# Cross attention with high and low keys as two tiles on 128 partitions, and scores as three split products on alternating 64-row halves

**Profile.** How to read it: one execution, slowest core, us unless ns; L and a number is a source line. 1 busy time by engine, 2 the same in 40 slices (tenths; PEclk the granted TensorE clock), 3 DMA queues, 4 the chain that set the end, 5 groups by cost and what they waited for, 6 DMA issues and landing times.

```text
span 711.9 us, 13645 instructions
## 1 busy us (share of the span) xinstructions
PE 650.6 (91%) x4270; PEld 564.9 (79%) x4270; DVE 577.0 (81%) x1169; ACT 392.8 (55%) x880; POOL 410.6 (58%) x471
## 2 busy tenths in 40 slices
PE   6789999998898888987999998899999999999997
PEld 5688888888788777876888887788888888888885
DVE  7889999999999999888777779674767777776783
ACT  4676777777766666614444435646444444444441
POOL 2574555554446778333666666703777777777960
PEclk9999999999999999999999999988999999999999
DMA  5521111111111110010000000100296556555501
GB/s 186 167 57 54 48 44 44 44 44 50 46 57 46 44 37 1 1 46 29 1 1 1 0 0 16 45 1 16 61 229 155 133 144 149 145 137 133 141 22 59
DMA packets 38543, 46.88 MB, mean 66 GB/s; under 512 B 6810, under 2 KB 29940, under 8 KB 38260
## 3 DMA queue, kind: packets, MB, share of 16 engines
q1 hardware_dynamic: 38516, 46.54, 24.4%
HBM read 45.18 MB, written 1.34 MB: 65 GB/s over the span
## 4 chain that ended last, share of the span: by engine, by line
PE 50%; DVE 31%; issue 12%; ACT 3%; DMA 2%; DVEq 1%; SPq 1%
PE ps L1278 14%; PE ps L1279 13%; PE ps L1280 13%; DVE xn L930 10%; DVE kT L897 6%; PE ps L1349 2%; ACT sc L700 2%; PE ps L1503 2%; DVE osum L921 2%; PE ps L1513 1%; DVE nmax L888 1%; PE ps L1350 1%; DMA c_raw<-in_ctx 1%; DVE oT_lo L1062 1%; DVE lastpv L909 1%
## 5 line engine op out<-in xcount | busy, mean ns | idle before, releaser
L1208 DVE TENSOR_TENSOR h_lo<-hid,h_hi 128x512 fp32r<-128x512 f32 x80 | 72.5, 945 | 62.4 <-ACT h_hi L792 62.4
L495 POOL TENSOR_TENSOR w_hi<-w_raw,ones 128x256 fp32r<-128x256 f32 x80 | 76.2, 952 | 72.3 <-PE ps L1280 72.3
L401 POOL TENSOR_TENSOR qd_hi<-q_hi,headmask 128x256 fp32r<-128x256 f32 x64 | 45.1, 726 | 118.7 <-PE ps L1350 100.1
L792 ACT ACTIVATE h_hi<-hid 128x512 fp32r<-128x512 f32 x80 | 46.3, 624 | 81.0 <-PE ps L1280 78.6
L605 ACT ACTIVATE probs<-ps,nmax 128x257 f32<-128x257 f32 x128 | 59.0, 474 | 54.5 <-DVE nmax L888 54.5
L497 POOL TENSOR_TENSOR w_lo<-w_raw,w_hi 128x256 fp32r<-128x256 f32 x80 | 83.7, 1046 | 6.3
L930 DVE TENSOR_TENSOR xn<-osum,rsum 32x64 f32 (+1 forms) x128 | 73.5, 575 | 2.1
L483 POOL TENSOR_TENSOR rot<-rcos,rbias 128x512 f32<-128x512 f32 x28 | 36.0, 1285 | 68.0 <-DVE rcos L1021 68.0
L782 ACT ACTIVATE hid<-ps,hbias 128x512 f32<-128x512 f32 x80 | 54.9, 688 | 33.6 <-PE ps L1280 30.7
L1224 DVE TENSOR_TENSOR hid<-hid,cwb 128x512 f32<-128x512 f32 x64 | 71.9, 1160 | 0.8 <-ACT hid L782 0.6
L1278 PE MATMUL ps<-xT_hi,w_hi 128*128 128x512 f32 x160 | 64.1, 400 | 3.9 <-ACT sc L700 3.1
(11 more groups left out here) (227 smaller groups left out, 1888.2 us busy)
## 6 DMA issues: line engine op xcount, KB each, us to landing
cwb<-cw_scratch SPq DMA_DIRECT2D x64, 256.0 KB, 3.9
c_raw<-in_ctx SPq DMA_DIRECT2D x32, 256.0 KB, 2.6
w_raw<-in_L_ffn_w SPq DMA_DIRECT2D x64, 128.0 KB, 3.4
wraw<-in_L_attn_qkv_w SPq DMA_DIRECT2D x24, 128.0 KB, 2.1
w_raw<-in_L_ffn_sw SPq DMA_DIRECT2D x16, 128.0 KB, 2.5
resid<-in_x SPq DMA_DIRECT2D x2, 512.0 KB, 3.9
vb<-vl_scratch SPq DMA_DIRECT2D x4, 256.0 KB, 4.9
w_raw<-in_L_attn_qkv_b SPq DMA_DIRECT2D x1, 1024.0 KB, 7.8
```

Source lines behind the costliest of these rows:

```text
L495: nc.gpsimd.tensor_tensor(hi, raw, one, ALU.mult).then_inc(s["ffn_hi_ready"], 1)
L1208: nc.vector.tensor_tensor(h_lo[par][:, cols], hid[par][:, cols], f32(h_hi[par][:, cols]), ALU.subtract)\
```

**Old kernel.**

- time before: 711.95 us, median of 3 runs (711.1, 711.95, 713.97)
- span of the profiled execution (its own time is given by the span alone): 711.9 us
- TensorE (PE) busy: 650.6 us, 91%
- VectorE (DVE) busy: 577.0 us, 81%
- GpSimd (POOL) busy: 410.6 us, 58%
- ScalarE (ACT) busy: 392.8 us, 55%

**Reference program.**

```python
B, S, D = 32, 32, 256          # batch, queries, model width; 257 context rows; 16 heads of 16
q = _split_heads(x_q @ wq.T + bq)
k = _split_heads(x_kv @ wk.T + bk)
v = _split_heads(x_kv @ wv.T + bv)
scores = jnp.einsum('bhqd,bhkd->bhqk', q, k) * scale
attn = jax.nn.softmax(scores, axis=-1)
out = jnp.einsum('bhqk,bhkd->bhqd', attn, v)
...
x = x + _L0_xattn_ref(_layernorm(x, axis=-1), ctx_1024, ...)
x = x + _L0_attn_ref(_layernorm(x, axis=-1), ...)
x = x + _L0_ffn_ref(_layernorm(x, axis=-1), ...)
```

**Modification.** The key tile becomes two tiles of 128 partitions, high keys and low keys, each for both halves of the model width, with 257 keys. ScalarE writes the high keys and VectorE the low keys in two instructions of 128 partitions each, where four of 64 partitions stood. A query block serves both groups of a 128-row half of the width: one mask is the sum of the masks of the two groups, so that the rows of one group are in partitions 0 to 63 and those of the other in 64 to 127, and the block is half as wide (GpSimd writes 2 x 256 columns per element, not 4 x 256). The copy of the high queries to the other partitions is gone. Each group's scores are three products over 64 rows (high x high, high x low, low x high), and the two groups of a half take turns. The buffers that borrow the query block's space later are laid out anew.

```diff
--- before.py
+++ after.py
@@ -99,10 +99,11 @@
         q_hi = sb("q_hi", [P, KD, T], F32R, stack=x1)
         q_lo = sb("q_lo", [P, KD, T], F32R, stack=x1)
         headmask = sb("headmask", [P, HX // KD, S], stack=x1)
+        halfmask = sb("halfmask", [P, HG, S], stack=x1)
         cl = sb("cl", [B, D], stack=x1)
         clT_hi = sb("clT_hi", [P, KD, P], F32R, stack=x1)
         clT_lo = sb("clT_lo", [P, KD, P], F32R, stack=x1)
-        kl = sb("kl", [P, NG, B], F32R, stack=x1)
+        kl = sb("kl", [P, 2, KD, B], F32R, stack=x1)
         vl = sb("vl", [B, D], stack=x1)
         vb = sb("vb", [P, B, NG, DX], stack=x1)
         c_raw = [sb(f"c_raw{i}", [P, KC, D], stack=x1) for i in range(2)]
@@ -110,14 +111,14 @@
         cT_lo = sb("cT_lo", [P, KD, KC * P], F32R, stack=x1)
 
 
-        kT = sb("kT", [P, NG, SK + 1], F32R, stack=x1)
+        kT = sb("kT", [P, 2, KD, SK + 1], F32R, stack=x1)
         v = [sb(f"v{i}", [P, KC, D], stack=x1) for i in range(2)]
-        qd_hi = [sb(f"qd_hi{i}", [P, KD, HX // KD, S], F32R, stack=x1) for i in range(2)]
-        qd_lo = [sb(f"qd_lo{i}", [P, KD, HX // KD, S], F32R, stack=x1) for i in range(2)]
-
-        bva_hi, bva_lo = ([u[:].rearrange("p m h q -> p (m h q)").rearrange("p (j c) -> p j c", c=P),
-                           w[:].rearrange("p k c -> p (k c)").rearrange("p (j c) -> p j c", c=P)]
-                          for u, w in ((qd_hi[0], cT_hi), (qd_lo[0], cT_lo)))
+        qd = [sb(f"qd{i}", [P, 2, KD, HG, S], F32R, stack=x1) for i in range(2)]
+        bva_rest = sb("bva_rest", [P, 4, P], F32R, stack=x1)
+
+        bva_hi, bva_lo = ([u, w[:].rearrange("p k c -> p (k c)").rearrange("p (j c) -> p j c", c=P)]
+                          for u, w in ((qd[0][:].rearrange("p s m h q -> p (s m h q)").rearrange("p (j c) -> p j c", c=P), cT_hi),
+                                       (bva_rest[:], cT_lo)))
         nmax = sb("nmax", [P, NG], stack=x1)
         probs = sb("probs", [P, NG, SK], stack=x1)
         probsT = sb("probsT", [P, NG, KC, P], stack=x1)
@@ -207,7 +208,7 @@
         names += """norm_step std_ready xn_ready""".split()
 
         names += """wT_ps wT_hi_ready wT_lo_ready bcol_ps bcol_ready xT_ps xT_hi_ready xT_lo_ready q_ps q_hi_ready
-            q_lo_ready qd_ready qs_ready xb_ready""".split()
+            q_lo_ready qd_ready halfmask_ready xb_ready""".split()
 
         names += """clT_ps clT_hi_ready clT_lo_ready kl_ps kl_hi_ready kl_lo_ready vl_ps vl_ready vl_out vb_in""".split()
 
@@ -391,15 +392,15 @@
             nc.gpsimd.affine_select(out=headmask[:], in_=headmask[:], compare_op=ALU.is_ge, fill=0.0, base=DX - 1,
                                     pattern=[[DX, HX // KD], [0, S]], channel_multiplier=-1).then_inc(s["mask_ready"], 1)
             pool.wait_ge(s["mask_ready"], 1)
+            nc.gpsimd.tensor_tensor(halfmask[:], headmask[:, 0:HG], headmask[:, HG:2 * HG], ALU.add).then_inc(s["halfmask_ready"], 1)
+            pool.wait_ge(s["halfmask_ready"], 1)
 
             def q_blocks(b, par):
 
-                for src, dst in ((q_hi, qd_hi[par]), (q_lo, qd_lo[par])):
+                for n, src in enumerate((q_hi, q_lo)):
                     one = f32(src[:, :, bass.ds(b * S, S)])
-                    sl = [one[:, m] for m in range(KD)]
-                    for m in range(KD):
-                        ins = nc.gpsimd.tensor_tensor(dst[:, m], sl[m].unsqueeze(1).to_broadcast([P, HX // KD, S]),
-                                                      headmask[:], ALU.mult)
+                    ins = nc.gpsimd.tensor_tensor(qd[par][:, n], one.unsqueeze(2).to_broadcast([P, KD, HG, S]),
+                                                  halfmask[:].unsqueeze(1).to_broadcast([P, KD, HG, S]), ALU.mult)
                 ins.then_inc(s["qd_ready"], 1)
 
             def split_piece(j, r, hi, lo):
@@ -579,17 +580,9 @@
             def keys_hi(n):
 
                 act.wait_ge(s["k_ps"], n + 1)
-                for e in range(2):
-                    for m in range(KD):
-                        nc.scalar.activation(kT[HALF[e], 2 * m + e, 0:KC * P], ps[HALF[e], KB, m * KC * P:(m + 1) * KC * P], ACT.Identity,
-                                             bias=bk[HALF[e], m:m + 1]).then_inc(s["k_hi_ready"], 1)
-
-            def queries_twice(b, par):
-
-                act.wait_ge(s["qd_ready"], b + 1)
-                for e in range(2):
-                    ins = nc.scalar.activation(qd_hi[par][HALF[1 - e]][:, :, e * HG:(e + 1) * HG], qd_hi[par][HALF[e]][:, :, e * HG:(e + 1) * HG], ACT.Copy)
-                ins.then_inc(s["qs_ready"], 1)
+                for m in range(KD):
+                    nc.scalar.activation(kT[:, 0, m, 0:KC * P], ps[:, KB, m * KC * P:(m + 1) * KC * P], ACT.Identity,
+                                         bias=bk[:, m:m + 1]).then_inc(s["k_hi_ready"], 1)
 
             def values(n, par):
                 act.wait_ge(s["v_ps"], n + 1)
@@ -616,7 +609,6 @@
                     queries_hi(2)
                     queries_hi(3)
                 if not last:
-                    queries_twice(b + 1, 1 - par)
                     keys_hi(b + 1)
                     values(b + 1, 1 - par)
                 probs_t(b)
@@ -648,15 +640,12 @@
             load_table(ACT.Exp)
             act.wait_ge(s["kl_ps"], 1)
             act.wait_ge(s["k_zero"], 1)
-            for e in range(2):
-                for m in range(KD):
-                    nc.scalar.activation(kl[HALF[e], 2 * m + e], ps[HALF[e], 3, m * B:(m + 1) * B], ACT.Identity,
-                                         bias=bk[HALF[e], m:m + 1]).then_inc(s["kl_hi_ready"], 1)
+            for m in range(KD):
+                nc.scalar.activation(kl[:, 0, m], ps[:, 3, m * B:(m + 1) * B], ACT.Identity, bias=bk[:, m:m + 1]).then_inc(s["kl_hi_ready"], 1)
             keys_hi(0)
             values(0, 0)
             stream_half(2)
             stream_half(3)
-            queries_twice(0, 0)
             weight_hi(WO)
             ctx_hi(1)
             step(0, 0, first=True)
@@ -890,12 +879,11 @@
 
             def keys_lo(n):
 
-                nc.vector.tensor_copy(kT[:, :, SK - 1:SK], f32(kl[:, :, bass.ds(n, 1)]))
-                for e in range(2):
-                    dve.wait_ge(s["k_hi_ready"], n * 4 + (e + 1) * KD)
-                    for m in range(KD):
-                        ins = nc.vector.scalar_tensor_tensor(kT[HALF[1 - e], 2 * m + e, 0:KC * P], ps[HALF[e], KB, m * KC * P:(m + 1) * KC * P],
-                                                             bk[HALF[e], m:m + 1], f32(kT[HALF[e], 2 * m + e, 0:KC * P]), ALU.add, ALU.subtract)
+                nc.vector.tensor_copy(kT[:, :, :, SK - 1:SK], f32(kl[:, :, :, bass.ds(n, 1)]))
+                dve.wait_ge(s["k_hi_ready"], n * KD + KD)
+                for m in range(KD):
+                    ins = nc.vector.scalar_tensor_tensor(kT[:, 1, m, 0:KC * P], ps[:, KB, m * KC * P:(m + 1) * KC * P],
+                                                         bk[:, m:m + 1], f32(kT[:, 0, m, 0:KC * P]), ALU.add, ALU.subtract)
                 ins.then_inc(s["k_ready"], 1)
 
             def last_row(b, par, early):
@@ -970,14 +958,13 @@
                                     f32(clT_hi[:, :, 0:B]), ALU.subtract).then_inc(s["clT_lo_ready"], 1)
             norm_stats(TT // 2, TT, s["x_in1"], lambda t: 16, lambda: (queries_lo(0), queries_lo(1), ctx_lo(0)))
             first_rows(TT // 2, TT)
-            dve.wait_ge(s["kl_hi_ready"], NG)
-            for e in range(2):
-                for m in range(KD):
-                    nc.vector.scalar_tensor_tensor(kl[HALF[1 - e], 2 * m + e], ps[HALF[e], 3, m * B:(m + 1) * B], bk[HALF[e], m:m + 1],
-                                                   f32(kl[HALF[e], 2 * m + e]), ALU.add, ALU.subtract).then_inc(s["kl_lo_ready"], 1)
+            dve.wait_ge(s["kl_hi_ready"], KD)
+            for m in range(KD):
+                nc.vector.scalar_tensor_tensor(kl[:, 1, m], ps[:, 3, m * B:(m + 1) * B], bk[:, m:m + 1],
+                                               f32(kl[:, 0, m]), ALU.add, ALU.subtract).then_inc(s["kl_lo_ready"], 1)
             dve.wait_ge(s["vl_ps"], 1)
             nc.vector.tensor_copy(vl[:], ps[0:B, 4, 0:D]).then_inc(s["vl_ready"], 1)
-            dve.wait_ge(s["kl_lo_ready"], NG)
+            dve.wait_ge(s["kl_lo_ready"], KD)
             keys_lo(0)
             stream_lo(2)
             stream_lo(3)
@@ -1340,16 +1327,12 @@
 
                 pe.wait_ge(s["k_ready"], b + 1)
                 pe.wait_ge(s["qd_ready"], b + 1)
-                pe.wait_ge(s["qs_ready"], b + 1)
-                for g in range(NG):
-                    m, h = g // 2, (g % 2) * HG
-                    qh = qd_hi[par][:, m, h:h + HG].rearrange("p h q -> p (h q)")
-                    ql = qd_lo[par][:, m, h:h + HG].rearrange("p h q -> p (h q)")
-
-                    nc.tensor.matmul(ps[:, g, 0:SK + 1], qh, kT[:, g], start=True, stop=False)
```

(11 more changed lines are left out.)

**Effect.** Change in run time: -4.4%.

The changed kernel takes 682.44 us, the median of 4 runs (676.99 to 684.63), against 711.89 us before (711.1 to 713.97). The ratio is 0.956, 95% interval [0.953, 0.959]. The span of the profiled execution is 682.2 us, its own time 684.06 us.

A forecast was written before the change was run, and what follows sets the result against it. VectorE's low keys were taken to pace the cross-attention loop, with TensorE the next limit. 8.44 - 0.85 (wait) - 0.10 (scores) = 7.49 us per element; 0.95 over some 30 elements is 28 us, so 684 us, range 678 to 694.

The forecast's parts named there:

- Main cause: Cross-attention loop: VectorE's low keys, 1.78 us an element, set the pace; two instructions of 128 partitions take 0.89 us off its chain.
- The gain per element: Cross-attention loop: an element falls from 8.44 to 7.49 us, 0.95 less, over some 30 steady elements 28 us.
- the idle time in TensorE's bracket: TensorE waits 0.76 to 0.85 us for the low keys; at most 0.85 us comes back before TensorE becomes the limit.
- 0.10 for the first: Scores to first mix product: overlapping halves save 0.30 us, of which a third counts, since keys still wait for VectorE.
- ScalarE sets no pace: Cross-attention loop: ScalarE also loses work, but does not set the pace; no gain was counted for it.
- GpSimd sets no pace: Cross-attention loop: GpSimd also loses work, but does not set the pace; no gain was counted for it.
- The score products: Twelve products replace eight (1.07 us); if 64-row halves overlap as in self attention, twelve take about 0.77 us.
- the halves don't overlap: Case for the score products: twelve add 0.48 us, the element takes 8.07 us, the kernel about 701 us; chance 1 in 10.
- multiplied one element by thirty: Whole kernel: 0.95 us saved per element over some 30 steady elements is 28 us, giving 684 us.

**Why the prediction was right on the time and wrong in its terms.**

The prediction was 684 us with a range of 678 to 694; the kernel took 682.4 us. The direction, the limit and the time came out, but the sum came out through two errors of opposite sign.

**Main cause: right.** The prediction said that the low keys on VectorE set the pace of the cross-attention loop, and that half as many instructions with the same columns take half the time. They went from 1.78 to 0.88 us. The cause of the measured gain is that: in the kernel before, leaving out two of the four low-key instructions took it from 713.1 to 686.7 us, and the loop element from 8.38 to 7.35 us. The other way round, the changed kernel with the low keys in four instructions again took 700.0 us instead of 682.4. Two low-key instructions an element are thus worth 26.4 us when left out of the old kernel, and 17.6 us when added to the new one; the likely reason for the difference is that other lists got shorter too, as told below, and cover part of the same wait.

**The gain per element: too small, 0.95 us forecast against 1.27 measured.** The step that failed was to take the idle time in TensorE's bracket, 0.85 us, for all that could come back. Between the same pair of elements (8.44 us before, 7.17 after) the starts say this:

| stretch on TensorE | before | after |
|---|---|---|
| scores to first mix product | 1.07 | 0.91 |
| mix to probabilities' transposes | 4.75 | 4.75 |
| these to the context transposes | 1.12 | 0.93 |
| context transposes to scores | 1.50 | 0.58 |

The prediction counted 0.85 for the last line and 0.10 for the first; they gave 0.92 and 0.16. In this pair the wait for the low keys was worth more by starts than by its bracket (the bar of the context transposes lasts 0.65 us where the scores start 0.58 us behind their start, so an idle time read behind such a bar is short). It had no term for the third line, 0.19: before, the copy of the values stood behind ScalarE's high keys, and TensorE's context transposes wait for that copy.

```profile
208.64 1.69 ACT L584 ACTIVATE kT<-ps,bcol 64x256 fp32r<-64x256 f32 x4 [0.27 <-PE ps L1280]
...
210.35 0.60 ACT L596 ACTIVATE v<-ps 128x512 f32<-128x512 f32 x1
...
209.88 1.09 PE L1374 MATMUL ps<-ident,probs 128*128 128x128 f32 x8
211.00 0.66 PE L1315 MATMUL ps<-ident,c_raw 128*128 128x128 f32 x4
```

Over the steady elements the four lines average 1.07, 4.76, 1.16 and 1.39 us before and 0.91, 4.76, 0.90 and 0.58 after: the wait gives 0.81, close to the forecast, the scores 0.16, and the third line 0.26, which is what the forecast mainly lacked. The prediction held that ScalarE sets no pace. Giving ScalarE its old work back cost 0.27 us per steady element and 4.3 us in all (686.7 us).

**"GpSimd sets no pace": true of its own list, but an instruction of VectorE got shorter beside it.** VectorE's normalised output, four instructions with both inputs in SBUF, took 2.41 us in the element shown below and 1.80 to 1.92 in steady elements after; GpSimd's query blocks fell from four instructions to two in the same stretch. Behind the loop of the kernel before, where GpSimd does nothing, the same four take 0.92 us:

```profile
206.89 2.41 DVE L930 TENSOR_TENSOR xn<-osum,rsum 32x64 f32 x4
...
300.96 0.92 DVE L930 TENSOR_TENSOR xn<-osum,rsum 32x64 f32<-32x64 f32 x4
```

That fits why the changed kernel with the low keys as slow as ever still took 700.0 us and not 713.1: its steady element was 7.71 us against 8.38, and VectorE's normalised output got shorter by some 0.6 us, which is nearly all of the 0.67. In the changed kernel itself it is off the path in the steady part, where TensorE is full. No run changed GpSimd's work alone, so that GpSimd is what slows VectorE is read from the traces and not isolated. The Trainium skill, page "GPSIMD Engine Reference", section "Specifications", has the SBUF interfaces shared with VectorE, with contention for VectorE instructions with two SBUF inputs. The traces fit it: the sums of the mix, with one input in PSUM, take 0.92 us for four in the loop, with a GpSimd instruction beside them, and 0.92 us behind it, without one.

**The score products: right in kind, size off.** The prediction took from the self attention (64 ns a record) that products of the two 64-row halves overlap, and put twelve at about 0.77 us; they take 0.91, and eight took 1.07. The last pair starts 0.70 us after the first, and the mix 0.21 us behind it. With every product over 128 rows instead, where none starts beside another, twelve take 1.52 us and the kernel 690.9 us. Without the pairing the change would still have been a clear gain. The case "the halves don't overlap", given 1 in 10, was priced too high: 701 us forecast, 690.9 measured. The Trainium skill, page "TensorEngine Tiling (Array Packing)", section "Key Properties", says that different tiles of the array can run weight loads and products in parallel, and that changing the tiling mode drains the engine. The trace agrees on the first by the paired starts, though its records do not name the half; for the second it has a pause of 0.17 us of the weight loads ahead of the 64-row products, which the same products over 128 rows do not have.

**The start: not foreseen, about 5 us lost.** The prediction multiplied one element by thirty. But the third element's context load, behind 1 MB of biases, ends TensorE's wait at about the same time in both kernels, 36.5 us into the span before and 35.7 after, and the changed kernel comes there sooner and waits longer: TensorE idles 4.8 us there, 2.4 before. After that idle the granted clock stands at half, 1.2 GHz, for some 10 us (24 and 21 matmuls in the two stretches of 4 us from 36 us on, against 40 and 38 at full clock with the loads moved), which the kernel before does not show at this place. It has a shorter stretch at half clock earlier instead, after 3.0 us of idle ahead of its first scores (0.75 us in the changed kernel). Two stretches of the kernel before, with TensorE's busy time and count, the granted clock, the DMA share and GB/s:

```profile
24.00:28.00 4.00, 2.96 (x11) 0.57 0.82 195
...
36.00:40.00 4.00, 3.53 (x30) 1.00 0.36 106
```

The first two elements take 24.6 us where they took 19.2. With the bias loads moved behind the twentieth element the wait is 0.26 us, the clock stays full there and the kernel takes 674.2 us, 8.2 us less. A faster loop is not the reason by itself: the changed kernel with the low keys in four instructions again, and the one with ScalarE's old work, start nearly as slowly (their first two elements take 23.3 us each), while the kernel before with two low-key instructions left out does not (18.8 us). Which part of the change moved the start stays open. The Trainium skill, page "TensorE: Matmul & The Clock Gate", Part 1, has the throttled clock as the default state that activity releases; the half clock behind the idle stretch fits it.

The sum as it was: some 29 elements save 34.8 us (28 forecast), the start gives back 3.6 after a first element that starts 1.9 us earlier, and what lies behind the last scores takes 1.5 us more.

**What to carry to other kernels.**

On VectorE and ScalarE an instruction over 64 partitions cost here what one over 128 costs with the same 256 columns (0.45 and 0.44 us on VectorE, 0.42 and 0.42 on ScalarE), so a layout that fills the partitions halves this work even where it makes TensorE's list longer; check then whether the extra products are of different row halves, which ran in pairs here. Read a wait by the distance between starts, and list every wait ahead of the same engine, small ones too, since the next one becomes the limit once the first is gone. A faster loop does not make its first loads land earlier: look at what the first elements wait for, and at the clock behind that wait.

**What the runs showed of the hardware.**

- Score products over 64 rows ran in pairs even when three of one half stood ahead of the other's in the program: starts 0.010 us apart, in place of 0.003, and no difference in time (683.4 and 682.4 us). Alternating them by hand bought nothing here.
- Four VectorE instructions of 32x64 elements with both inputs in SBUF took 0.92 us with GpSimd idle, 1.80 to 1.92 us beside two GpSimd instructions of 0.74 us, 2.41 us before the change, beside about three, and 2.89 us in the late elements, where GpSimd works through the whole stretch.
- One idle stretch of 4.8 us on TensorE was followed by about 10 us at half clock, and the element then took 11.1 us, against 7.1 at full clock with the loads moved.
